# A head's eight products side by side, summed by two reductions and one add

### What is the reference?

```python
kv = jnp.einsum('bhil,bhjl->bijhl', k_, v_)          # k and v are both ctx here, 8 x 8 channel pairs
y = jnp.fft.irfft(jnp.fft.rfft(kv, n=2 * L) * jnp.fft.rfft(ssm_kernel, n=2 * L), n=2 * L)[..., :L]
out = y + kv * D[None, None, None, :, None]
out = jnp.einsum('bijhl,bhil->bjhl', out, q_)        # eight products for each output, summed
...
x = x + _L0_xattn_ref(ctx_2048, ctx_2048, _layernorm(x), L0_xattn_ssm_kernel, L0_xattn_D, 8)
x = x + _L0_ffn_ref(_layernorm(x), gate_up, down)    # 4-bit weights, silu(gate) * up, down, RMS norm
```

### What does the change do?

The product tensor `z` turns from eight planes of 96 columns into 96 columns of eight neighbours, so that the eight terms of one output lie side by side. The three products write it with a step of eight elements. The six adds become a reduction of four neighbours (the tail), a reduction of eight neighbours and one add of the tail. GpSimd no longer sums the tail of the first group's last two heads, its semaphore goes, and the products of a head wait for the last add of the head before.

```diff
-        z = sb("z", [P, LB, 8, HW], F32)
+        z = sb("z", [P, LB, HW, 8], F32)
...
-                V.tensor_tensor(over(z[:, 0, 0, 0:1], [ZS, LB], [HW, 3], [1, HC]),
+                if not isinstance(n, int) or n:
+                    dve.wait_ge(head_summed, n)
+
+                V.tensor_tensor(over(z[:, 0, 0, 0:1], [ZS, LB], [1, 4], [8, HC]),
+                                over(yv, [512, LB], [HC, 4], [1, HC]),
+                                over(q, [QS, LB], [B, 4], [1, HC]), ALU.mult)
+
+                V.tensor_tensor(over(z[:, 0, B, 4:5], [ZS, LB], [8 * B + 1, 3], [8, HC]),
                                 over(psA[:, 0, HC:HC + 1], [512, LB], [HC, 3], [1, HC]),
-                                over(qd, [QS, LB], [B, 3], [1, HC]), ALU.mult)
-
-                V.tensor_tensor(over(z[:, 0, 3, 0:1], [ZS, LB], [HW + B, 4], [1, HC]),
-                                over(yv, [512, LB], [HC, 4], [1, HC]),
-                                over(q, [QS, LB], [0, 4], [1, HC]), ALU.mult)
-
-                V.tensor_tensor(over(z[:, 0, 7, HC // 2:HC], [ZS, LB], [HC // 2, 2], [1, HC // 2]),
+                                over(q, [QS, LB], [0, 3], [1, HC]), ALU.mult)
+
+                V.tensor_tensor(over(z[:, 0, HC // 2, 7:8], [ZS, LB], [8 * HC // 2, 2], [8, HC // 2]),
                                 over(psA[:, 0, 4 * HC:4 * HC + 1], [512, LB], [0, 2], [1, HC // 2]),
                                 over(q, [QS, LB], [HC // 2, 2], [1, HC // 2]), ALU.mult).then_inc(conv_used, 1)
 
-            def sum_terms(n, s, tail_on_pool=False):
+            def sum_terms(n, s):
 
                 dve.wait_ge(conv_used, n + 1)
-                z8, tail = z[:, :, :, 0:HC], z[:, :, :, HC:HW]
-                link(V.tensor_tensor(z8[:, :, 0:4], z8[:, :, 0:4], z8[:, :, 4:8], ALU.add))
-                if not tail_on_pool:
-                    link(V.tensor_tensor(ze[:, :, :, :], tail[:, :, 4:6], tail[:, :, 6:8], ALU.add))
-                link(V.tensor_tensor(z8[:, :, 0:2], z8[:, :, 0:2], z8[:, :, 2:4], ALU.add))
-                if not tail_on_pool:
-                    link(V.tensor_tensor(ze[:, :, 0, :], ze[:, :, 0, :], ze[:, :, 1, :], ALU.add))
                 a = aT[:, :, s * HC:(s + 1) * HC]
-                link(V.tensor_tensor(a, z8[:, :, 0], z8[:, :, 1], ALU.add))
-                if tail_on_pool:
-                    dve.wait_ge(tail_summed, 2 * (n - HG + TAILS + 1))
+                V.tensor_reduce(ze[:, :, 0, :], z[:, :, HC:HW, 4:8], AX.X, ALU.add)
+                link(V.tensor_reduce(a, z[:, :, 0:HC, :], AX.X, ALU.add))
                 V.tensor_tensor(a[:, :, 0:HC // 2], a[:, :, 0:HC // 2], ze[:, :, 0, :], ALU.add)\
                     .then_inc(head_summed, 1)
```

More of the change, by code:

```diff
@@ L191, in xattn_ffn @@
         conv_used = sem("conv_used")
-        tail_summed = sem("tail_summed")
         head_summed = sem("head_summed")
@@ L218, in xattn_ffn @@
         BEFORE = 3
-        TAILS = 2
         EARLY = BEFORE + HG + 2
@@ L369, in low_products @@
                 nc.gpsimd.tensor_tensor(kv[:, par, 1, :], prod[:, :], kv[:, par, 0, :], ALU.subtract).then_inc(kv_lo, 1)
[L371 to L379, removed]
             pool.wait_ge(ctx_placed, 4)
@@ L394, in _ @@
                     head(s + 2, s + 2)
-                if s >= HG - TAILS:
-                    sum_tail(s)
                 low_weights(BEFORE + s - 1)
@@ L518, in terms @@
                 yv, q = psA[:, 0, 0:1], qT[:, 0, s, 0:1]
-                qd = qT[:, 0, s, B:B + 1]
                 QS, ZS = HG * HW, 8 * HW
-                V.tensor_tensor(over(z[:, 0, 0, 0:1], [ZS, LB], [HW, 3], [1, HC]),
-                                over(psA[:, 0, HC:HC + 1], [512, LB], [HC, 3], [1, HC]),
-                                over(qd, [QS, LB], [B, 3], [1, HC]), ALU.mult)
-                V.tensor_tensor(over(z[:, 0, 3, 0:1], [ZS, LB], [HW + B, 4], [1, HC]),
-                                over(yv, [512, LB], [HC, 4], [1, HC]),
-                                over(q, [QS, LB], [0, 4], [1, HC]), ALU.mult)
@@ L680, in _ @@
                 unpack(BEFORE + s)
-                sum_terms(s, s, s >= HG - TAILS)
+                sum_terms(s, s)
             dve.wait_ge(down_in, 16)
@@ L1133, in _ @@
                 unit(last_group, t)
-LINKS = 107
+LINKS = 75
 _INS = ['x', 'ctx_2048', 'L0_xattn_ssm_kernel', 'L0_xattn_D', 'L0_ffn_gate_up_packed', 'L0_ffn_gate_up_scales',
```

### What does the profiler show before the change?

How to read it: one execution, slowest core, us unless ns; L and a number is a source line. 1 busy time by engine, 2 the same in 40 slices (tenths; PEclk the granted TensorE clock), 3 DMA queues, 4 the chain that set the end, 5 groups by cost and what they waited for, 6 DMA issues and landing times.

```text
span 670.8 us, 8830 instructions
## 1 busy us (share of the span) xinstructions
PE 541.7 (81%) x3130; PEld 306.2 (46%) x3130; DVE 536.5 (80%) x1041; ACT 237.8 (35%) x399; POOL 204.2 (30%) x122
## 2 busy tenths in 40 slices
PE   1464465455987789999899889998998899999995
PEld 1343244343554445554455545544554455444442
DVE  7699999999889998695899997858999978422232
ACT  2524644565643322135522121355221213422200
POOL 3473564453375875000333420003344200000000
PEclk9767777755988999999999999999999999999998
DMA  8200002002100100005111000052110000200001
GB/s 178 56 17 27 22 16 80 0 1 50 45 17 18 30 17 16 1 1 172 49 32 32 17 16 2 0 168 51 31 31 16 16 0 1 63 1 1 0 17 47
DMA packets 19504, 22.72 MB, mean 34 GB/s; under 512 B 4554, under 2 KB 13258, under 8 KB 19466
## 3 DMA queue, kind: packets, MB, share of 16 engines
q1 hardware_dynamic: 17162, 18.06, 10.3%
q10 hardware_dynamic: 2304, 4.20, 2.2%
HBM read 17.97 MB, written 4.28 MB: 33 GB/s over the span
## 4 chain that ended last, share of the span: by engine, by line
DVE 45%; PE 31%; issue 10%; ACT 5%; POOL 4%; DMA 2%; SPq 1%; ACTq 0%; DVEq 0%; POOLq 0%
PE psF L1045 15%; PE psF L1033 11%; DVE z L538 9%; DVE hT L627 6%; DVE z L526 5%; PE psA L990 4%; DVE z L541 3%; DVE z L522 3%; DVE ze L540 3%; DMA ct<-in_ctx_dram 2%; DVE hT L631 2%; DVE xlT L628 2%; DVE hT L644 2%; DVE aT L545 2%; DVE z L530 1%
## 5 line engine op out<-in xcount | busy, mean ns | idle before, releaser
L1033 PE MATMUL psF<-xlT,wgu 128*128 128x512 f16 x1056 | 236.0, 382 | 8.5 <-ACT wd L757 8.5
L990 PE MATMUL psA<-kv,toe 128*128 128x288 f16 x960 | 142.8, 313 | 66.8 <-POOL kv L369 29.3
L1033 PEld LDWEIGHTS psF<-xlT,wgu 128*128 128x128 f16 x1056 | 103.8, 99 | 130.5 <-issue 13.2
L990 PEld LDWEIGHTS psA<-kv,toe 128*128 128x128 f16 x960 | 99.5, 106 | 110.5 <-issue 53.1
L329 POOL TENSOR_TENSOR prod<-kT 128x1024 f32<-128x1024 f32 x32 | 79.5, 2484 | 227.8 <-ACT kT L757 116.3
L1045 PE MATMUL psF<-wd,hT 128*128 128x512 f16 x528 | 115.6, 379 | 0.0
L1045 PEld LDWEIGHTS psF<-wd,hT 128*128 128x128 f16 x528 | 51.5, 98 | 60.9
L757 ACT ACTIVATE hT<-sg 128x512 f16<-128x512 f32 x44 | 27.8, 632 | 133.4 <-DVE sg L638 133.4
L538 DVE TENSOR_TENSOR z<-z 128x1024 f32<-128x1024 f32 x32 | 69.4, 2170 | 0.3
L757 ACT ACTIVATE kv<-prod 128x1152 f16<-128x1152 f32 x32 | 37.2, 1161 | 87.2 <-POOL prod L332 87.2
L638 DVE SCALAR_TENSOR_TENSOR sg<-psF,cst,sg 128x512 f32<-128x512 f32 x44 | 32.8, 746 | 34.9 <-PE psF L1033 30.2
(11 more groups left out here) (121 smaller groups left out, 554.7 us busy)
## 6 DMA issues: line engine op xcount, KB each, us to landing
toe<-toe_scratch SPq DMA_DIRECT2D x32, 256.0 KB, 3.2
ct<-in_ctx_dram SPq DMA_DIRECT2D x16, 256.0 KB, 4.4
xt<-in_x_dram SPq DMA_DIRECT2D x16, 256.0 KB, 4.7
out_dram<-xt ACTq DMA_DIRECT2D x16, 256.0 KB, 2.9
xlT<-_ffn_gate_up_packed_dram SPq DMA_DIRECT2D x1, 704.0 KB, 9.4
packed_d<-n_L_ffn_down_packed_dram SPq DMA_DIRECT2D x1, 352.0 KB, 6.9
toe_scratch<-aT SPq DMA_DIRECT2D x1, 80.0 KB, 6.1
aT<-_L_xattn_ssm_kernel_dram SPq DMA_DIRECT2D x1, 64.0 KB, 1.9
```

The source lines that it names most:

```text
L990: last = T.matmul(psA[:, l, 0:NP_], toe[:, par, a, (l - m) * P:(l - m + 1) * P], kv[:, par, b, m * NP_:(m + 1) * NP_], start=(m == 0 and i ...
L1033: last = T.matmul(psF[:, 2 * par + which, :], wgu[:, a, k, c0:c0 + P], xlT[:, b, k, :], start=(k == 0 and i == 0), stop=(k == LB - 1 and i ...
```

### What were the times without the change?

| what | value |
|---|---|
| median time of three runs | 673.0 us |
| span of the profiled execution | 670.8 us |
| TensorE busy (matmuls) | 541.7 us, 81% |
| VectorE busy | 536.5 us, 80% |
| ScalarE busy | 237.8 us, 35% |
| GpSimd busy | 204.2 us, 30% |
| VectorE busy in 65 to 136 us (first group), of 71.0 us | 69.83 us |
| VectorE and TensorE busy in 340 to 440 us (third group), of 100 us | 92.28 us and 92.52 us |
| lines 538 to 548 (the six adds) on VectorE, 32 heads | 69.4 + 23.6 + 28.3 + 9.2 + 13.6 + 9.3 us |
| lines 522 to 530 (the three products), 32 heads | 30.4 + 38.9 + 13.3 us |
| third group: start of the first add (line 538) of two heads in a row | 340.58 us and 351.04 us |
| second group: first product of its first and of its seventh head | 193.43 us and 265.25 us |

### Did it help?

Change in run time: -3.2%.

The changed kernel takes 651.1 us (median of four runs) against 672.0 us for the kernel before, a ratio of 0.968 with a 95% interval of 0.966 to 0.971. The profiled execution spans 647.8 us in place of 670.8.

What follows compares the result with a forecast made beforehand. VectorE sets the pace in the third and fourth group until TensorE's 9.03 us a head takes over. Gains of 17 us there and 9 in the second group make 26, less a few for moved waits: 651 us, range 641 to 668.

Steps and rivals of the forecast that it cites:

- The six adds become 3.1 us, undisturbed by GpSimd: Sum of a head's terms on VectorE: two reductions and a small add, 0.57 + 2.29 + 0.25 us, undisturbed beside GpSimd.
- The products cost the same in the new layout: VectorE's products stay at 2,048 elements a head and were expected to cost the same in the new layout.
- VectorE's head falls to 8.0 us, TensorE's 9.03 us take over, 17 us in the third and fourth group: Third and fourth group: heads every 9.03 us, not 10.46; 1.4 us a head over six intervals in each group.
- In the second group TensorE needs an estimated 10.5 us a head, so 9 us more: Second group: heads every 12.0 us on average; TensorE with weight transposes needs an estimated 10.5 us, saving 9 us.
- The first group gains nothing: First group's sums: 3.34 us becomes 3.1 for six heads, 2.54 becomes 3.1 for the two with GpSimd-summed tails.
- The strongest way to the other side: writes 32 bytes apart halve the products' speed, 690 us: Products 2.4 us more a head, 19 us in the first group, gain elsewhere eaten; about 690 us; chance of slower 0.12.
- waits that move: Waits moving to other VectorE instructions when GpSimd's work shifts; a few us off the 26 us gain.

### Why was the prediction right, and which of its terms were not?

The main cause of the gain is that the sum over a head's eight terms no longer waits for GpSimd. (The 32 heads are worked in four groups of eight.) In the third group of the kernel before the first add took 3.25 us beside a GpSimd product and the six adds 5.61 us; the two reductions and the add take 3.14 us in the same place. With GpSimd's products of the third and fourth group cut to a few elements the kernel before fell from 671.2 to 654.9 us with its six adds in place, and the six adds to 3.52 us; the changed kernel fell by 1.4 us at most. So a head won 2.09 us by no longer waiting, 0.38 by the shorter sum (3.52 to 3.14), and lost 1.37 on the products, which write more slowly in the new layout: 1.10 in all, against 1.12 measured (10.46 to 9.34 us). That is shown for the third and fourth group, which gave 11.2 us; for the second, which gave 11.5, the same cause is read from the two traces and no run took GpSimd's work away.

The Trainium skill (SBUF — State Buffer, "Who interferes with whom") says that a VectorE instruction with two inputs in SBUF contends with a GpSimd instruction that reads SBUF. The traces agree: the adds are of that kind, the large reduction has one input and stayed between 2.26 and 2.30 us in all heads, and the changed kernel's last add, which has two again, took 0.29 to 0.87 us. No run changed the number of inputs alone.

Point by point:

- *The six adds become 3.1 us, undisturbed by GpSimd.* Right: 3.14 us, from two rows about other instructions (a reduction over 2,048 elements at 2.29 us, a statistics instruction that took its usual time beside GpSimd).
- *The products cost the same in the new layout.* Wrong, and the largest error. From the first product to the next instruction they took 2.33 us before and 3.70 us after, 1.37 us more a head. An element takes 1.80 ns in place of 1.04 ((2014 - 631) / 768 against (1215 - 415) / 768), and the cause is the step of eight elements (32 bytes) with which they write: with products and reductions both free of a step (the kernel then leaves out the sum of the eight terms) the first product was back at 1.22 us and the kernel took 641.1 us, so the step costs about 10 us.
- *VectorE's head falls to 8.0 us, TensorE's 9.03 us take over, 17 us in the third and fourth group.* Wrong, because of the products. VectorE keeps the pace at 9.34 us a head (10.46 - 2.47 + 1.37 = 9.36), which is 1.1 us less and not 1.4, and the last interval of a group, whose adds GpSimd had left alone, got 1.0 us longer (8.29 to 9.33 us). The stretches from head 16 on gave 5.7 + 5.5 = 11.2 us. With products and reductions free of a step TensorE did take over, at 8.85 us a head, and the same stretches gave 8.9 + 8.6 = 17.5 us: the 17 us were right but for the products. The runs bear it out from the other side too: cutting GpSimd's products gave the kernel before 18.2 us there, the step takes 3.2 + 3.1 = 6.3 us back, and 18.2 - 6.3 = 11.9 is near the 11.2 measured.
- *In the second group TensorE needs an estimated 10.5 us a head, so 9 us more.* No row was given for that estimate. The group gained 11.5 us (143.0 to 131.5): heads came every 9.9 us on average, and TensorE was busy 126.3 of 131.5 us, so it was near its limit there, but at less than 10.5. One sum that took 7.97 us (from 220.66 us on) has a counterpart of 3.71 us. This is read from the two traces.
- *The first group gains nothing.* Right: heads 12.4 us apart before, 12.7 after, and its stretch grew by 0.8 us.
- *The strongest way to the other side: writes 32 bytes apart halve the products' speed, 690 us.* The mechanism came true for the most part (1.04 to 1.80 ns an element, 1.37 us a head in place of 2.4), the price did not. It charged the first group in full; the group hardly noticed, because VectorE's unpacking there waits for GpSimd anyway. With the step removed from the changed kernel most heads of the first group came only 0.3 us sooner (12.41 in place of 12.68), and the unpacking took 1.1 us longer.

So the prediction is right in its main step, that sums by reduction no longer wait for GpSimd, and wrong about the products' cost and, with it, about TensorE taking over in the third and fourth group. Those two groups gave 6 us less than forecast and the second 2.5 us more, and the forecast had taken some 4 us off its 26 for waits that move. That these come together at 651.1 us against 651 predicted is luck.

### What carries over to other kernels?

Before counting instructions or elements, read the spread of one instruction's duration across the kernel: an add of one shape that takes 1.2 us in one place and 3.3 in another may be waiting inside itself, where the profile counts the wait as busy time, as it did here. Replacing it by a form that does not wait (here a reduction with one input) can be worth more than making it shorter: 2.09 against 0.38 us a head. Price the layout that the new form wants on the side that writes it as well: here a step between elements cost 0.76 ns an element written (steps of 16 and 32 bytes) and 0.70 ns an element read (384 bytes), and it was to be put where fewer elements pass. Where an engine keeps meeting another one's long instructions, time saved in between can come back as a longer wait at the next meeting (here 1.1 of 1.37 us a head in the first group), so count it in full only where that engine has no such wait left.

### What did the runs show of the hardware that was not expected?

- VectorE's float32 products with a PSUM and an SBUF input write at 1.04 ns an element without a step, and at 1.80 with a step of 32 bytes and also with one of 16 bytes (1,024 elements: 1.22, 2.01 and 2.01 us). The Trainium skill (SBUF — State Buffer, in "Door 1: The DMA port swizzle") wants at least two accesses on each 16-byte line for full bandwidth, and also says that four float32 can be stepped over for free. The 1.80 ns at a step of 16 bytes agree with the first and not with the second, and the measurement decides.
- A reduction that reads with a step of 384 bytes takes 1.74 ns an element in place of 1.04 (2,048 elements: 3.72 and 2.28 us). Reading runs of four neighbours in two places costs nothing (2.28 us).
- GpSimd's product of 1,024 elements took 2.23 us at 310.53 us and 2.62 us at 329.69 us, where VectorE's subtraction of line 623, with two SBUF inputs, had begun at 329.51 us and ended at 330.20. The difference of 0.39 us is near what was left of that instruction, as if GpSimd waited in its turn; no run took that apart.
